# A six-layer transformer on one core: first hidden products in the last attention unit, next layer's first x tile in the last group, table built in two halves

**Profiler page.** The page is one execution under the profiler, slowest core; times in us unless marked ns, Lnnn a source line. Parts: engine busy times, 40 slices in busy tenths (PEclk is TensorE's granted clock), DMA queues, the critical chain, the costliest instruction groups (busy, mean ns, idle before and its releaser), DMA issues.

```text
span 3775.6 us, 118356 instructions
## 1 busy us (share of the span) xinstructions
PE 3438.1 (91%) x46324; PEld 2804.6 (74%) x46324; DVE 3247.9 (86%) x4952; ACT 2026.9 (54%) x3948; POOL 2271.1 (60%) x1505
## 2 busy tenths in 40 slices
PE   4776999998899998899998899998999998999998
PEld 3555777777777777777777777777777777777776
DVE  4787999995999995999995999995999985999985
ACT  2333566653566653566653566653566653566653
POOL 2333766663766663766663766663766663766662
PEclk9787999999999999999998999999999999999998
DMA  1001000001000001000001000000000001000000
GB/s 42 8 6 33 1 0 0 0 0 30 1 0 0 0 0 30 1 0 0 0 0 30 1 0 0 0 0 30 1 0 0 0 0 30 1 0 0 0 0 23
DMA packets 41695, 25.21 MB, mean 7 GB/s; under 512 B 18316, under 2 KB 40080, under 8 KB 40848
## 3 DMA queue, kind: packets, MB, share of 16 engines
q1 hardware_dynamic: 41616, 23.99, 2.2%
HBM read 21.88 MB, written 2.10 MB: 6 GB/s over the span
## 4 chain that ended last, share of the span: by engine, by line
PE 51%; DVE 20%; issue 15%; ACT 11%; DVEq 1%; POOL 1%; SPq 0%; DMA 0%; ACTq 0%; POOLq 0%
PE banks L561 41%; DVE t L1026 6%; DVE banks L1017 5%; ACT sq L469 5%; PE banks L693 5%; PE banks L682 3%; ACT prob L473 3%; DVE ssq L1037 1%; ACT sq L465 1%; PE banks L615 1%; DVE x_l L933 1%; DVE x_nm L920 1%; DVE t L1011 1%; DVE xf L1043 1%; PE banks L806 1%
## 5 line engine op out<-in xcount | busy, mean ns | idle before, releaser
L359 POOL TENSOR_TENSOR rinv<-rinv,neghalf 128x16 f32<-128x16 f32 x384 | 1123.9, 2927 | 32.1
L465 ACT ACTIVATE sq<-banks 128x512 f32<-128x512 f32 x384 | 230.3, 600 | 973.1 <-PE banks L561 973.1
L369 POOL TENSOR_TENSOR qk<-t,rinv 128x1024 f32<-128x1024 f32 x384 | 732.1, 1907 | 31.9 <-DVE t L1026 2.2
L561 PE MATMUL banks<-wqkv_hi,xs_hi 128*128 128x512 f32 (+1 forms) x1536 | 598.4, 390 | 65.1 <-DVE t L1026 40.0
L357 POOL TENSOR_SCALAR rinv<-ssq 128x16 f32<-128x16 f32 x384 | 96.3, 251 | 794.2 <-DVE ssq L1037 794.2
L1011 DVE TENSOR_TENSOR t<-banks,tab 128x1024 f32<-128x1024 f32 x384 | 470.2, 1224 | 92.4 <-ACT sq L469 68.1
L561 PE MATMUL banks<-wqkv_hi,xs_lo 128*128 128x512 f32 (+1 forms) x1536 | 526.0, 342 | 0.0
L561 PE MATMUL banks<-wqkv_lo,xs_hi 128*128 128x512 f32 (+1 forms) x1536 | 525.8, 342 | 0.0
L1037 DVE TENSOR_REDUCE ssq<-sq 128x16 f32<-128x1024 f32 x384 | 464.2, 1209 | 19.2 <-ACT sq L469 19.2
L1026 DVE TENSOR_TENSOR t<-banks,t 128x1024 f32<-128x1024 f32 x384 | 470.5, 1225 | 1.0
L1017 DVE TENSOR_TENSOR banks<-banks,tab 128x1024 f32<-128x1024 f32 x384 | 469.9, 1224 | 0.6
(11 more groups left out here) (124 smaller groups left out, 6496.7 us busy)
## 6 DMA issues: line engine op xcount, KB each, us to landing
wcur<-in_L_ffn_Wqkv_dram SPq DMA_DIRECT2D x6, 1536.0 KB, 6.4
wcur<-in_L_ffn_Wo_dram SPq DMA_DIRECT2D x6, 512.0 KB, 7.3
xr<-in_x_dram SPq DMA_DIRECT2D x4, 512.0 KB, 6.5
ctxs<-in_ctx_dram SPq DMA_DIRECT2D x32, 64.0 KB, 1.7
out_dram<-xr SPq DMA_DIRECT2D x8, 256.0 KB, 2.4
wcur<-in_L_ffn_W_dram SPq DMA_DIRECT2D x6, 341.0 KB
wcur<-in_L_ffn_W_dram SPq DMA_DIRECT2D x6, 128.0 KB
wcur<-in_L_ffn_b_dram SPq DMA_DIRECT2D x30, 0.5 KB
```

What stands on the lines that cost most here:

```text
L359: pool.tensor_tensor(rinv[:, k, :, :], rinv[:, k, :, :], neghalf[:, :].rearrange("p (a b) -> p a b", a=2), ALU.pow).then_inc(S("a_rinv"), 1)
L369: pool.tensor_tensor(qk[:, k, :, :, :], t1[:, k, :, :, :], rinv[:, k, :, :].unsqueeze(3).to_broadcast([P, 2, HH, DH]), ALU.mult).then_inc( ...
L465: act.activation(sq[:, k, 0, :, :], src[:, 0, :].rearrange("p (h d) -> p h d", d=DH), ACT.Square).then_inc(S("a_sq_q"), 1)
L561: return pe.matmul(dst, a, b, start=start, stop=stop, skip_group_check=True)
```

**Starting point.**

| what | value |
|---|---|
| median of three runs | 3775.24 us (3772.39 to 3777.84) |
| profiled execution, its own time | 3777.93 us |
| its span | 3775.6 us |
| TensorE busy | 3438.1 us (91%) |
| VectorE busy | 3247.9 us (86%) |
| ScalarE busy | 2026.9 us (54%) |
| GpSimd busy | 2271.1 us (60%) |
| GpSimd's power operation on the norms (L359), mean | 2927 ns |
| chain that ended last | TensorE 51%, VectorE 20%, issue 15%, ScalarE 11% |

**Task.**

```python
def attn_layer(x, Wqkv, qs, ksc, Wo):          # B=64, n=64, DIM=128, 16 heads of 64
    q, k, v = heads(x @ Wqkv)
    q = l2norm(q) * qs
    k = l2norm(k) * ksc
    q = q * cos * scale + rotate_half(q) * sin * scale
    k = k * cos / scale + rotate_half(k) * sin / scale
    return local_attention(q, k, v) @ Wo       # windows of 32
def ffn_layer(x, g, bln, W1, b1, W2, b2):      # hidden 341
    xn = layernorm(x) * g + bln
    a, gate = jnp.split(xn @ W1 + b1, 2, -1)
    return a * gelu(gate) @ W2 + b2
for i in range(6):
    x = attn_layer(shift_tokens(x), ...) + x
    x = ffn_layer(shift_tokens(x), ...) + x
```

**Patch.** Feed-forward entry: TensorE issues the shift of group 1 and the first of three pairs of hidden products of group 0 inside the last unit, between its value product and the transposes of `o`; group 0 is taken out of the loop. Layer entry: the copy, transposes, evacuation and split of the next layer's first x tile go into the last group; the q products no longer wait for `f_res`, the k products still do. The table is built in two halves, the crossed one ahead of the first reduction of squares, the direct one after the first rotated product. The first layer's tile is prepared ahead of the loop, and the last layer prepares a tile that nothing uses.

```diff
@@ -503,12 +503,11 @@
                 if within(i, k, 2):
                     evac_v(n + 2, k)

+            act.wait_ge(S("x_out"), TILES)
+            copy_x(0, 0)
+            evac_x(0, 0, 0)
+            copy_x(0, 1)
             with act.Fori(0, DEPTH) as l:
-                act.wait_ge(S("f_res"), l * GROUPS)
-                act.wait_ge(S("x_out"), TILES)
-                copy_x(l, 0)
-                evac_x(l, 0, 0)
-                copy_x(l, 1)
                 squares_q(l, 0, 0, first=True)
                 squares_k(l, 0, 0)
                 evac_x(l, 1, 1)
@@ -552,7 +551,11 @@
                 with act.Fori(0, GROUPS - 1) as g:
                     gelus(g)
                     evac_xn(g + 1)
+                act.wait_ge(S("f_res"), l * GROUPS + 1)
+                copy_x(l + 1, 0)
                 gelus(GROUPS - 1)
+                evac_x(l + 1, 0, 0)
+                copy_x(l + 1, 1)


         @block.tensor
@@ -658,7 +661,7 @@
                 mm(TB[0:64, 0, 0:XW], xc[:, 0:64], identw[:, :])
                 mm(TB[64:128, 0, 0:XW], xc[:, 64:128], shiftw[:, :]).then_inc(S("a_xT"), 1)

-            def project(l, t, par, half, dst):
+            def project(l, t, par, half, dst, res=None):


                 pe.wait_ge(S("a_xhi"), l * TILES + t + 1)
@@ -668,6 +671,8 @@
                     return a[:, c:c + HH * DH]

                 for n, done in enumerate(("a_q", "a_k")):
+                    if n == 1 and res is not None:
+                        pe.wait_ge(S("f_res"), res)
                     mm(dst[:, n, :], xs_hi[:, par, 0:P], part(wqkv_hi, n), stop=False)
                     mm(dst[:, n, :], xs_hi[:, par, 0:P], part(wqkv_lo, n), start=False, stop=False)
                     if n == 0:
@@ -733,7 +738,7 @@
                     m = mm(Y, oT[:, r, :], wcur[:, c:c + DM], start=r == 0, stop=r == PAIRS - 1)
                 m.then_inc(S("a_y"), 1)

-            def step(l, i, k):
+            def step(l, i, k, while_draining=None):
                 s, n = 4 * i + k, l * UNITS + 4 * i + k + 1

                 transpose_p(n)
@@ -756,6 +761,8 @@
                 m.then_inc(S("a_pv"), 1)
                 if within(i, k, 1):
                     scores(n + 1, l * OUTS + 4 * i + k + 1)
+                else:
+                    while_draining()
                 if within(i, k, 4):

                     pe.wait_ge(S("a_sum"), n + 3)
@@ -769,13 +776,12 @@
                 if within(i, k, 2):
                     values(l, n + 1, (k + 2) // 2 % 2, k % 2)

+            transpose_x(0, 0)
             with pe.Fori(0, DEPTH) as l:
                 pe.wait_ge(wa_loaded, (l + 1) * 16 * ATTN_DMAS)
                 pe.wait_ge(S("w_split"), 2 * l + 1)

-                pe.wait_ge(S("f_res"), l * GROUPS)
-                transpose_x(l, 0)
-                project(l, 0, 0, 0, QB)
+                project(l, 0, 0, 0, QB, l * GROUPS)
                 transpose_x(l, 1)

                 project(l, 0, 0, 1, RB)
@@ -806,10 +812,11 @@
                         m = pe.transpose(FX[:, P * t:P * t + P], fxn[:, t, :], ident[:, :])
                     m.then_inc(S("f_tr"), 1)

-                def hidden(g):
+                def hidden(g, js=(0, 1, 2)):

                     pe.wait_ge(S("f_xhi"), l * GROUPS + g + 1)
-                    for j, (h0, hn) in enumerate(HJ):
+                    for j in js:
+                        h0, hn = HJ[j]
                         for a in range(2):
                             c = HID * a + h0
                             dst = banks[0:hn, 2 + 2 * j + a, :]
@@ -820,7 +827,7 @@
                             m = mm(dst, w1_hi[:, c:c + hn], fx_lo[:, :], start=False)
                         m.then_inc(S("f_hid"), 1)

-                def project_out(g, meanwhile=None):
+                def project_out(g, meanwhile=None, after_gate=None):

                     pe.wait_ge(S("f_res"), l * GROUPS + g)
                     for j, (_, hn) in enumerate(HJ):
@@ -828,6 +835,8 @@
                             meanwhile()
                         pe.wait_ge(S("f_h"), (l * GROUPS + g) * 3 + j + 1)
                         rows = hn + 1 if j == 2 else hn
+                        if j == 1 and after_gate is not None:
+                            after_gate()
                         for t in range(GT):
                             m = mm(FY[:, P * t:P * t + P], fhT[0:rows, j, P * t:P * t + P],
                                    wcur[0:rows, C_W2 + DM * j:C_W2 + DM * (j + 1)], start=j == 0 and t == 0, stop=j == 2)
@@ -842,20 +851,26 @@
                     if k == 2:
                         transposed(0)

-                run_steps(pe, l, step, first_group)
-                heads_out((l + 1) * UNITS, 1)
-                hold(pe, wm_loaded, (l + 1) * 16 * MLP_DMAS)
-                hold(pe, S("w1_split"), l + 1)
-
-                hold(pe, S("a_res"), (l + 1) * OUTS)
-
                 def shifted_next(g):

                     pe.wait_ge(S("f_xT"), l * GROUPS + g)
                     shifted(g)

-                shifted_next(1)
-                with pe.Fori(0, GROUPS - 2) as g:
+                def while_draining():
+
+                    shifted_next(1)
+                    hold(pe, wm_loaded, (l + 1) * 16 * MLP_DMAS)
+                    hold(pe, S("w1_split"), l + 1)
+                    hidden(0, (0,))
+
+                run_steps(pe, l, lambda l, i, k: step(l, i, k, while_draining), first_group)
+                heads_out((l + 1) * UNITS, 1)
+
+                hold(pe, S("a_res"), (l + 1) * OUTS)
+                hidden(0, (1, 2))
+                transposed(1)
+                project_out(0, lambda: shifted_next(2))
+                with pe.Fori(1, GROUPS - 2) as g:
                     hidden(g)
                     transposed(g + 1)
                     project_out(g, lambda: shifted_next(g + 2))
@@ -863,7 +878,7 @@
                 transposed(GROUPS - 1)
                 project_out(GROUPS - 2)
                 hidden(GROUPS - 1)
-                project_out(GROUPS - 1)
+                project_out(GROUPS - 1, after_gate=lambda: transpose_x(l + 1, 0))


         @block.vector
@@ -1078,18 +1093,24 @@
                 if within(i, k, 4):
                     rotated(l, s + 4, k % 2)

+            dve.wait_ge(S("x_out"), TILES)
+            split_x(0, 0, 0)
             with dve.Fori(0, DEPTH) as l:

                 dve.wait_ge(wa_loaded, (l + 1) * 16 * ATTN_DMAS)
-                dve.wait_ge(S("x_out"), TILES)
                 st = wcur[:, C_S:C_END].rearrange("p (m d) -> p m d", m=4)
-                dve.tensor_tensor(tab[:, :, :, :], rot[:, :, :, :].rearrange("p s n d -> p (s n) d").unsqueeze(2).to_broadcast([P, 4, HH, DH]),
-                                  st.unsqueeze(2).to_broadcast([P, 4, HH, DH]), ALU.mult).then_inc(S("tab_ready"), 1)
-                dve.wait_ge(S("tab_ready"), l + 1)
-                dve.wait_ge(S("f_res"), l * GROUPS)
-                split_x(l, 0, 0)
+                rots = rot[:, :, :, :].rearrange("p s n d -> p (s n) d")
+
+                def build_table(m, done):
+                    dve.tensor_tensor(tab[:, m:m + 2, :, :], rots[:, m:m + 2, :].unsqueeze(2).to_broadcast([P, 2, HH, DH]),
+                                      st[:, m:m + 2, :].unsqueeze(2).to_broadcast([P, 2, HH, DH]), ALU.mult).then_inc(S(done), 1)
+
+                build_table(2, "tab_crossed")
                 sum_squares(l, 0, 0, first=True)
+                dve.wait_ge(S("tab_crossed"), l + 1)
                 rotated(l, 0, 0)
+                build_table(0, "tab_direct")
+                dve.wait_ge(S("tab_direct"), l + 1)
                 direct(l, 0)
                 add_products(l, 0, 0, first=True)
                 split_x(l, 1, 1)
@@ -1158,6 +1179,7 @@
                 gate(GROUPS - 2)
                 add_out(GROUPS - 2)
                 gate(GROUPS - 1)
+                split_x(l + 1, 0, 0)
                 add_out(GROUPS - 1)
```

**Forecast.** The prediction took the serial chains at each layer's two seams as the bound: 11 us from the next-layer seam plus 6.5 from the feed-forward seam, less 0.5 at the end, 17 of 3775.2, giving 3758 us, range 3744 to 3772.

**After the run.** The edit hardly moved the run time (-0.38%).

The changed kernel takes 3760.73 us (median of seven runs, 3758.21 to 3765.58) against 3775.24 us for seven runs of the kernel before. The ratio is 0.9962 with a 95% interval of 0.9951 to 0.9974: faster by 0.26 to 0.49%. The profiled execution took 3760.73 us.

What follows compares the result with a forecast made beforehand.

Steps and rivals of the forecast that it cites:

- the seam into the next layer: Between layers: a reduction 3.5 us sooner, less about 1.15 us for the half table; net 2.2 us at five seams, 11 us.
- the seam into the feed-forward part: End of attention: shift and six hidden products no longer follow the residual; perhaps 1.1 us gained, six times, 6.5 us.
- the transposes of `o` would be held up by 1.5 to 3 us: Last attention unit: ready at 3125.30, they wait 1.5 to 3 us behind the shift and six hidden products.
- The q product can start when the feed-forward products end: Layer seam: x, its transposes and split precede the closing add, so q starts right after the feed-forward products.
- a first reduction of squares 3.5 us sooner: Layer seam, VectorE: the reduction of squares starts near 3201.2 instead of 3204.70, some 3.5 us sooner.
- The transposes hold up the last group: Last feed-forward group: transposes of the next x tile delay its products by 0.5 us.
- The second half of the table: VectorE, between the rotated and the direct product: costs about 1.15 us, half of 2.29.
- The table load of ScalarE: Layer seam: the 1.28 us load lands in front of the q squares, where it still counts.
- The path to a slower kernel: Both seams: losses at the half table and the drain end the time near 3784 us; chance of slower 0.05.
- a second half of the table that waits behind GpSimd's power operation on the norms: Layer entry, VectorE: if it waits behind that operation (2.93 us), 2.3 us are lost per layer.
- a drain of the last unit: End of attention, on the path to a slower kernel: the drain loses 1.5 us.

**Why the time was right and the division was not.**

The prediction said 3758 us and the kernel took 3760.73, but of the forecast gain of 17 us it put 11 on the seam into the next layer and 6.5 on the seam into the feed-forward part. The runs show the reverse: one move, the shift of group 1 into the last attention unit, is the main cause. Made alone on the kernel before, it brought 19 us (ratio 0.9948, 0.9935 to 0.9962), by the ratios more than the whole change (0.9962, 0.9951 to 0.9974), though the intervals overlap. Its trace shows 14.7 us of this between the last `o` and the first feed-forward add, 12.7 of them between the last residual and the statistics of group 1. That the sum of the prediction came out is in part luck: the layer entry was put too high and the feed-forward entry too low, and the two errors made up for each other.

**The feed-forward entry: mechanism named, size wrong.** The prediction saw that the shift would no longer follow the residual and gave 1.1 us a layer, because the transposes of `o` would be held up by 1.5 to 3 us. The statistics of group 1 came 2.43 us after the last residual and come 0.31 us after it now, 2.1 us less, as means of six layers. The transposes of `o` started 0.75 us after `o` began and start 2.0 us after it now in five of six layers: held up by 1.25 us. The instructions behind them got that back: the output product took 1.16 instead of 2.08 us, with TensorE's granted clock at 1.00 instead of 0.50. So the residual came hardly later after `o`, 4.66 us against 4.59 as a mean. That return was missing from the sum.

**What the prediction did not separate: shift and hidden products.** It took both as useful work in a gap. The hidden products brought nothing that the runs show. The quick output product does not hang on them: without them it took 1.16 us as well, in four of six layers with the shift alone and in all six with the shift and the new layer entry. The hidden products stand ahead of the transposes of `o`, on the chain to the last residual: 4.48 us from `o` to that residual with them and 3.29 without, both at the full clock; where the clock was lower without them, it was 4.1 to 4.7 us. With the shift kept and the products put back behind the residual the changed kernel took 3754.41 us (ratio 0.9941 to the kernel before), against 0.9962 with them, intervals overlapping; on the kernel before, the entry with them gave 0.9973 (0.9963 to 0.9982) and without them 0.9948 (0.9935 to 0.9962), intervals apart.

**The layer entry: the step that failed.** "The q product can start when the feed-forward products end", with a first reduction of squares 3.5 us sooner. It starts 2.1 to 2.6 us after them. With TensorE's loop over the layers written out six times the gap vanished, so it goes with the jump back to the start of the loop's code, not with data. The trace of the changed kernel has that jump as a branch of 3.4 to 3.8 us at each of the five seams, with one 16 KB transfer on the instruction queue starting inside it; branches of the loops within a layer took at most 0.24 us. In the kernel before the same jump ran beside the wait for x and ended within 0.4 us of it, so it cost next to nothing there and the prediction put it at nothing. The Trainium skill, "Runtime: NRT & Kernel Launch", section "Instruction fetch mechanics", says that a taken branch to code outside the small window that the engine holds must fetch it before going on; this trace agrees, with that transfer in each of the five long branches. Behind the gap the first products ran at a granted clock of 0.53 to 0.58, much as in the kernel before (0.50 to 0.62); with the loop written out it was 1.00 at the last seam. As a mean of five seams, the reduction came 2.0 us sooner after the add that closes the layer, and 1.4 us sooner counted from the add before that one, not 3.5.

**The terms that held, and one that did not.** The transposes hold up the last group by 0.63 us (forecast 0.5). The second half of the table costs 1.13 us (forecast 1.15). The table load of ScalarE, expected ahead of the q squares, ran at 3181.27 while TensorE was still at the feed-forward products and cost nothing. Net of the five seams in the changed kernel's trace: 2.01 - 1.13 - 0.63 = 0.25 us each, where 2.2 was forecast (3.5 less 1.15 is 2.35). The layer entry alone, without the other seam's change, gave 6.5 us (ratio 0.9983, 0.9974 to 0.9992), still short of 11.

**The path to a slower kernel did not come.** The prediction named a second half of the table that waits behind GpSimd's power operation on the norms, and a drain of the last unit, from its `o` to the last residual, longer by 1.5 us. The half table did not wait: it took 1.21 to 1.22 us in every layer. The drain grew by 0.07 us as a mean. The 3784 us given for this path is not what its terms add up to, which is 3781 us, or 3788 if the 6.5 us forecast for the feed-forward entry are lost as well.

What stays open: the hidden products' cost of 8 to 9 us is a distance between ratios, of which one pair of profiled executions shows 2.1 us and the other 4.2; and why the lower clock falls into some drains and not others. VectorE's last instruction of the stage ahead of the layers, which no kernel here changes, started between 357.7 and 363.3 us in the traces, so single spans carry some 5 us that are no kernel's.

**What to carry to other kernels.**

Work put into a gap helps only if it leaves the chain; if it stands ahead of the instruction that the chain waits for, it must be shorter than the wait that it fills. Of two things moved together, try each alone: here one gave 19 us by itself, and with the other beside it 10. And before a seam is shortened by data dependences, look whether the engine that should start sooner has a jump to make there: the trace records the branch, here 3.4 to 3.8 us long.

**What the runs showed of the hardware.**

VectorE's product for the table and GpSimd's subtraction for the weight split, which both read two SBUF tensors, did not run side by side: whichever started first made the other wait. In the kernel before VectorE's whole table began at 3197.77 and took 2.29 us, and GpSimd's subtraction, begun at 3198.05, took 4.24 us:

```profile
3198.05 4.24 POOL L348 TENSOR_TENSOR wqkv_lo<-wcur,wqkv_hi 128x1024 fp32r<-128x1024 f32 x1 [0.18 <-POOL wqkv_hi L346]
```

In the changed kernel that subtraction began first, at 3183.08, and took 2.35 us; VectorE's half table, begun 0.22 us later, took 3.21 instead of 1.22 us. The Trainium skill, "SBUF — State Buffer", section "Who interferes with whom", states this as an exclusive lock on a port that the two engines share, with the issue order deciding who waits; the traces agree for this pair. GpSimd's power operation on the norms reads two tensors as well, of 128x16, and held nothing up: it ran from 3189.75 for 2.93 us, and the second half of the table, begun at 3190.27, took 1.22 us. An operation's time in one trace need not hold where its start is moved.

In the drain, TensorE's products of 512 columns came 0.43 us apart at a granted clock of 0.50 and 0.23 at 1.00, so the same filler is short in one layer and long in the next.

TensorE's jump back to the start of the loop over the layers took 3.4 to 3.8 us in the changed kernel, VectorE's 0.06 us.
